# RWKV time-mix and quantised SwiGLU block on Trainium2: the addition of the two time-mix shares moved from VectorE to GpSimd, in three pieces

**Profiler page.** The page is one execution under the profiler, slowest core; times in us unless marked ns, Lnnn a source line. Parts: engine busy times, 40 slices in busy tenths (PEclk is TensorE's granted clock), DMA queues, the critical chain, the costliest instruction groups (busy, mean ns, idle before and its releaser), DMA issues.

```text
span 2269.2 us, 51036 instructions
## 1 busy us (share of the span) xinstructions
PE 2147.6 (95%) x14272; PEld 1399.1 (62%) x14272; DVE 2079.0 (92%) x3238; ACT 1337.9 (59%) x2800; POOL 1255.8 (55%) x1805
## 2 busy tenths in 40 slices
PE   5547999999999999999999999999999999999997
PEld 2235666666666666666666666666666666666654
DVE  8878999999999999999999999999999999999875
ACT  5766656665666566656665666566656665666311
POOL 5525566555655665565556655665656556655431
PEclk9667999999999999999999999999999999999999
DMA  7310222232222222322222222222222222222221
GB/s 238 106 52 24 59 50 52 77 69 51 53 76 64 56 52 59 82 56 50 61 64 68 57 60 64 68 57 60 64 50 71 63 65 50 71 63 59 47 56 45
DMA packets 302457, 146.89 MB, mean 65 GB/s; under 512 B 266929, under 2 KB 266929, under 8 KB 301113
## 3 DMA queue, kind: packets, MB, share of 16 engines
q1 hardware_dynamic: 295200, 143.01, 25.6%
q10 hardware_dynamic: 6944, 0.29, 0.2%
HBM read 63.47 MB, written 16.86 MB: 35 GB/s over the span
## 4 chain that ended last, share of the span: by engine, by line
PE 80%; DVE 9%; issue 5%; ACT 2%; POOL 2%; DMA 1%; DVEq 0%; SPq 0%; POOLq 0%; ACTq 0%
PE bank L1290 54%; PE bank L1411 18%; PE bank L1306 6%; PE bank L281 1%; DVE amax L362 1%; DVE tq L370 1%; PE bank L751 1%; DVE nq L372 1%; DVE h L1234 1%; POOL h2l L569 1%; DVE bank L366 1%; POOL mixed L875 0%; DVE h2l L377 0%; DVE h L368 0%; DMA tab<-in_L_ffn_w_up_dram 0%
## 5 line engine op out<-in xcount | busy, mean ns | idle before, releaser
L1290 PE MATMUL bank<-w_gu,xT 128*128 128x352 f16 x5952 | 901.5, 313 | 10.0 <-DMA xT<-hxl 7.2
L1290 PEld LDWEIGHTS bank<-w_gu,xT 128*128 128x128 f16 x5952 | 582.5, 98 | 327.8 <-DMA xT<-hxl 7.6
L1290 PE MATMUL bank<-mixed,w_pr 128*128 128x256 f16 x4608 | 517.4, 274 | 0.0
L1290 PEld LDWEIGHTS bank<-mixed,w_pr 128*128 128x128 f16 x4608 | 453.1, 98 | 67.1
L1411 PE MATMUL bank<-w_dn,h2T 128*128 128x512 f16 x2112 | 470.6, 381 | 6.3 <-DMA h2T<-h2l 6.0
L1411 PEld LDWEIGHTS bank<-w_dn,h2T 128*128 128x128 f16 x2112 | 206.9, 98 | 245.7 <-DMA h2T<-h2l 9.9
L304 ACT ACTIVATE before<-bank,a_before 128x128 f32<-128x128 f32 x768 | 275.8, 482 | 19.6 <-ACT before L297 12.8
L980 ACT ACTIVATE sg<-bank 128x352 f32<-128x352 f32 x256 | 118.4, 463 | 273.4 <-PE bank L1290 271.9
L304 ACT ACTIVATE mixed<-bank,a_now 128x128 f32<-128x128 f32 x768 | 279.1, 551 | 0.0
L382 ACT ACTIVATE sq<-h 128x704 bf16<-128x704 f32 x128 | 100.8, 788 | 296.0 <-DVE h L368 295.9
L432 POOL TENSOR_SCALAR st<-st 128x1 f32<-128x1 f32 x128 | 119.0, 929 | 278.1 <-DVE st L428 274.6
(11 more groups left out here) (117 smaller groups left out, 3111.5 us busy)
## 6 DMA issues: line engine op xcount, KB each, us to landing
xa<-in_L_attn_x_dram SPq DMA_DIRECT2D x64, 256.0 KB, 2.7
x<-in_L_attn_x_dram SPq DMA_DIRECT2D x64, 256.0 KB, 2.8
out_dram<-x SPq DMA_DIRECT2D x64, 256.0 KB, 2.0
tab<-mod_dram SPq DMA_DIRECT2D x8, 1024.0 KB, 4.7
w_dn<-in_L_wmod_dram SPq DMA_DIRECT2D x4, 1024.0 KB, 7.5
h2T<-h2l SPq DMA_TRANSPOSE x256, 2.8
tab<-in_L_ffn_w_gate_dram SPq DMA_DIRECT2D x11, 256.0 KB, 3.9
tab<-in_L_ffn_w_up_dram SPq DMA_DIRECT2D x11, 256.0 KB, 4.5
```

What stands on the lines that cost most here:

```text
L1290: last = nc.tensor.matmul(out, left[k][a], right[k][b], start=(k == 0 and i == 0), stop=(k == n - 1 and i == 2))
```

**Starting point.**

| What | Before |
|---|---|
| Time, median of 3 runs | 2268.7 us |
| The profiled execution's own time | 2270.98 us |
| Its span | 2269.2 us |
| TensorE matmul busy (PE) | 2147.6 us, 95% |
| VectorE busy (DVE) | 2079.0 us, 92% |
| ScalarE busy (ACT) | 1337.9 us, 59% |
| GpSimd busy (POOL) | 1255.8 us, 55% |
| The addition L1240, 128x1536 float32 on VectorE | 64 times, mean 1905 ns, 121.9 us |
| Chain of work that ended last | PE 80%, DVE 9%, issue 5%, ACT 2%, POOL 2% |

**Reference program.**

```python
h = _layernorm(x) * (1 + ca) + sa
# attention part
shifted = jnp.pad(h, ((0, 0), (1, 0), (0, 0)))[:, :-1]
k_in = h * time_mix_key + shifted * (1.0 - time_mix_key)
v_in = h * time_mix_value + shifted * (1.0 - time_mix_value)
r_in = h * time_mix_receptance + shifted * (1.0 - time_mix_receptance)
k, v, r = k_in @ Wk.T, v_in @ Wv.T, sigmoid(r_in @ Wr.T)
# wkv: a scan over the rows with num, den; then (r * wkv) @ Wo.T + bo
x = x + ga * attention
# feed-forward part, with rows and weights rounded to FP4 in blocks of 16
h = _layernorm(x) * (1 + cb) + sb
x = x + gb * fp4_linear(silu(fp4_linear(h, w_gate)) * fp4_linear(h, w_up), w_down)
```

**Modification.** The addition `mix` leaves VectorE's list of instructions and enters GpSimd's, where it stands after the copies of the scan's carried values and ahead of the bias addition and of the low part of `rw`. It is made in three instructions of 512 columns, one for each projection, and each signals by itself. ScalarE's high-part copy of a projection waits for that projection's piece alone. In the four filling turns VectorE keeps a wait for the shares of the tile.

```diff
-        mix_v = sem("mix_v")
+        mix_p = sem("mix_p")
...
 (ln1_last, ScalarE)
-                act.wait_ge(mix_v, nth(act, mix_v, later(n, -1)))
+                act.wait_ge(mix_p, nth(act, mix_p, later(n, -1)))
...
 (GpSimd)
+                def mix(n):
+                    pool.wait_ge(hT_s, nth(pool, hT_s, n))
+                    for m in range(3):
+                        nc.gpsimd.tensor_tensor(now[:, m], now[:, m], before[:, m, :, 0:P], ALU.add).then_inc(mix_p, 1)
...
+                    if runs(later(g, 5)):
+                        mix(later(g, 5))
...
 (high_inputs, ScalarE)
-                    act.wait_ge(mix_v, nth(act, mix_v, n))
                     for m in inputs:
+                        act.wait_ge(mix_p, nth(act, mix_p, n, m + 1))
                         nc.scalar.copy(kin[:, m, 0, :, at:at + P], now[:, m]).then_inc(kinh_s, 1)
...
 (VectorE, step)
-                    if runs(n5):
-                        mix(n5)
                     if fills(g):
+                        dve.wait_ge(hT_s, nth(dve, hT_s, n5))
                         quantise_down(j + 5, q)
...
-                def mix(n):
-                    dve.wait_ge(hT_s, nth(dve, hT_s, n))
-                    nc.vector.tensor_tensor(now[:, :, :, :], now[:, :, :, :], before[:, :, :, 0:P], ALU.add).then_inc(mix_v, 1)
```

More of the change, by code:

```diff
@@ L154, in rwkv_swiglu_kernel @@
         dn_t, fin_v, fin_p = sem("dn_t"), sem("fin_v"), sem("fin_p")
-        PER = {ln1_v: 2, ln1_p: 3, ln1_s: 1, ln1_t: 1, hT_s: 25, mix_v: 1, kinh_s: 3, kinl_p: 3,
+        PER = {ln1_v: 2, ln1_p: 3, ln1_s: 1, ln1_t: 1, hT_s: 25, mix_p: 3, kinh_s: 3, kinl_p: 3,
                kvr_t: 3, exp_s: 2, cin_p: 2, cout_p: 2, wkv_v: 12, rwh_s: 1, rwl_p: 1,
```

**Outcome.** The edit hardly moved the run time (+0.39%).

The changed kernel takes 2277.27 us, the median of 6 runs (2275.81 to 2278.63), against 2268.53 us for the kernel before (6 runs, 2267.89 to 2270.46). The ratio is 1.0039 with a 95% interval of 1.0028 to 1.0050: slower by 8.7 us.

A forecast was written before the change was run, and what follows sets the result against it. The prediction took TensorE to bound the repeating turns, so only the filling could move the end: -1.4 + 0.5 - 1.0 - 0.5 + 1.2 = -1.2 us, giving 2267.5 us, between 2261 and 2274.

The forecast's parts named there:

- The sum for the filling turns: Five turns filling the pipeline before 212.94, where TensorE waits for the first transposed row: -1.2 us in all.
- -1.4: First filling turn: the addition leaves the path, where it also stretched a GpSimd multiplication; about -1.4 us.
- +0.5: Second filling turn: three GpSimd pieces in a row take longer than the one addition, so GpSimd's later work slips about 0.5 us.
- -1.0: Third filling turn: the pieces fit under the long reciprocal, less what both engines lose running at once; about -1.0 us.
- -0.5: Fourth filling turn: the pieces fit under the long reciprocal, less what both engines lose running at once; about -0.5 us.
- +1.2: Fifth filling turn: GpSimd, on the path, gets 3.8 us more, less about 2.3 no longer lost to the addition and waiting.
- Some 54 such turns should keep their length: Repeating turns of 32.3 us: TensorE stays full, GpSimd works about 22.8 us, neither GpSimd nor VectorE becomes the limit.
- GpSimd's later scale parts: Inside a repeating turn: scale parts VectorE reads come perhaps 0.5 us later, against microseconds of room before the down product.
- The sentence for the other side: Repeating turns: GpSimd delay and lost overlap make TensorE wait 0.2 us in each of 54, about 11 us; slower, chance 0.14.
- Buys nothing there: Repeating turns: taking an addition of about 1.9 us a turn off VectorE gains no time, as TensorE is the limit.

**Why the prediction was wrong.**

**What the change did.** It made the kernel slower, 2277.27 us against 2268.53. The main cause: GpSimd's three additions now run beside the two VectorE lines that finish `th` (L1277 and L1280), both of which read two operands from SBUF, and the engines hold each other up. On average those lines went from 0.64 and 0.69 us to 0.87 and 1.43. Right behind them stands VectorE's first gating of the turn (the first product of `silu` and the up half), which frees the PSUM bank that TensorE needs 7.3 us into its gate and up products. It used to be ready 5.15 us behind the down products and now is at 6.07 (medians). In 38 of 50 ordinary turns only the second line was stretched and the turn kept its 32.33 us; in the other 12 both were, to about 1.6 us each, and exactly those 12 turns became longer. The number that shows the cause: with one operand of each of the two lines in PSUM, and the whole of the change left in place, the time fell to 2264.73 us and the 56 repeating turns from 1822.5 to 1814.3 us. The same edit on the kernel before left its time where it was (2267.23 us, ratio 0.9998, interval 0.9989 to 1.0007) and its 56 turns at 1814.8 us against 1815.3.

**The sum for the filling turns was nearly right, in part by luck.** The prediction put the five turns that only fill the pipeline at -1.2 us, as -1.4, +0.5, -1.0, -0.5 and +1.2. The first gate product came 1.35 us earlier (211.59 for 212.94), but 0.75 us of that stood ahead of the first addition. The five turns themselves gave -1.7, +0.3, -0.7, +0.7 and +0.7, -0.6 us in all. Four have the forecast sign and lie within 0.5 us. The fourth has the wrong sign, and in it the lines that finish `th` took 1.02 and 1.64 us beside GpSimd's work: what failed in the repeating turns shows there already.

**Where it failed: "Some 54 such turns should keep their length".** The step that failed is that one. It was derived from busy sums, 22.8 us of 32.3 for GpSimd (21.8 in the middle turn measured) and TensorE full, and the mutual hold-up was priced in the filling turns alone. For the repeating turns the prediction put a cost only on GpSimd's later scale parts (perhaps 0.5 us, with room to spare), and didn't lay the three additions over the lines that VectorE runs at that very moment. What the runs showed in its place is a hold-up of 0.86 us in 38 of the 50 ordinary turns and of 1.8 us in the other 12, on top of the 0.33 us by which VectorE came later to these lines, against a room of about 2 us. The trace of before had all that was needed: the shares are ready just as the reciprocal ends, so the additions start there; `th` follows, then the gating; and one of these very lines beside a GpSimd instruction had been seen at 1.42 us in the filling. In the trace, the 56 repeating turns went from 1815.3 to 1822.5 us.

**The sentence for the other side named it.** It said that a GpSimd delay with the lost overlap could eat VectorE's room of under 2 us, so that TensorE waits 0.2 us a turn, 2279 us in all. The outcome is 1.7 us from that. Its form was different: not an even 0.2 us, but 0.2 to 0.5 us in 12 of the 50 ordinary turns (4.3 us against 0.75) and more in the six turns in which the hardware loop jumps back to its start (7.8 us against 4.1). It was given a chance of 0.14.

**VectorE's relief.** "Buys nothing there" was right. With the addition left out on every engine the repeating turns gained 0.4 us over the kernel before, and the first gate product came 8.9 us earlier. Of VectorE's 121.9 us, 73.9 came back as longer lines.

**The later scale parts were real but not enough.** They ended 0.64 us later in a turn than before (15.31 us behind the down products, 14.67 before), VectorE came to `th` 0.33 us later (2.78 us behind the down products, 2.45 before), and the rest is the stretched lines. With the PSUM operands both went away together, so no run gives the delay of the scale parts a price of its own. With GpSimd making those parts first they ended at 11.6 us, and the kernel took 2315.63 us, since its low parts then ran beside another VectorE line with two SBUF operands (0.89 to 1.25 us on average). With the additions also held back until `th` was done, it took 2344.73 us: `th` was quick, but the low parts met the next lines and the down products waited for their rows. In neither order did GpSimd's list come through without meeting a VectorE line with two SBUF operands; taking away the second SBUF operand was what helped.

**What stays open.** The medians lie 8.7 us apart, the two profiled executions 4.8 us, so some 4 us of the loss are seen in no trace. And 3.7 of the 7.2 us stand in the six turns of the loop's turn-round, where the two lines kept 0.63 and 0.69 us: what can be seen coming in there is VectorE's lateness from the turns before (`th` was done about 4.3 us behind the down products, 3.8 before). There TensorE stood for up to 1.8 us with no waited-for engine in the profile ("issue": 4.9 us in all, 1.9 before, 2.1 with the PSUM operands). The extra goes away with the PSUM operands, but by what path it arises was not tried.

**What to carry to other kernels.**

Before work goes to GpSimd, lay its instructions over VectorE's list at the time when their inputs are ready, and mark the VectorE lines that read two tensors from SBUF: here such a meeting cost up to the length of the other engine's instruction, and either engine could be the one held up. Then ask how much room the line behind them has before the engine that sets the pace needs it; here the relief of an engine that wasn't the limit was worth 0.4 us in 56 turns, and its lateness cost all that went over the room. Where the meeting can't be moved, try one operand in a PSUM bank that is free at that time.

**What the runs showed of the hardware.**

In these traces a VectorE line with two SBUF operands and a GpSimd instruction that reads SBUF don't overlap: they take turns. Which of them is held up goes by who begins first, to about a tenth of a microsecond. In the 12 long turns L1277 began 0.11 to 0.20 us behind a GpSimd addition and took 1.5 to 1.6 us in place of 0.63; one addition alone takes about 1.2 us. In the other 38 ordinary turns it began earlier than the addition or at most 0.11 us behind, kept 0.63 us, and the first addition took 1.3 to 1.8 us instead. It holds for float32 (`th`), for bfloat16 with float32 (`tq`, `nq`) and for float16 (`h2l`, 1.27 and 1.48 us for 0.52), and with a tiny instruction as the one that is held up (128x1 on GpSimd, 1.61 us beside VectorE's long addition, 0.23 alone). VectorE's lines with one operand in PSUM (L1123 0.68 us, L1277 in its PSUM form 0.67 us) kept their length in the same place, and so did the reciprocal, which has one input (3.35 us beside GpSimd's 1.27 us products). The Trainium skill, "SBUF — State Buffer", section "Who interferes with whom", says this: a VectorE instruction with two SBUF inputs contends with a GpSimd instruction that reads SBUF, one with at most one SBUF input outside the two-port modes does not, and whoever issues first has the shared ports for the whole instruction. The traces here agree: 1.60 us for the line with both inputs in SBUF and 0.67 us with one in PSUM, and 0.63 us where the same line with two SBUF inputs began first.

In the turn in which the hardware loop jumps back to its start VectorE stood for 2.6 us for nothing that the profile shows, before and after alike (15.4 us in six times ahead of `fin`, L1114 and L1123). Those six turns had no room left before the change: the first gating came 7.4 to 7.6 us behind the down products there, against a median of 5.15.
